# The causal mask of the maximum pass added by VectorE into a scratch, with slots in threes and the stages around it reordered

**Profile.** The page is one execution under the profiler, slowest core; times in us unless marked ns, Lnnn a source line. Parts: engine busy times, 40 slices in busy tenths (PEclk is TensorE's granted clock), DMA queues, the critical chain, the costliest instruction groups (busy, mean ns, idle before and its releaser), DMA issues.

```text
span 2620.1 us, 57354 instructions; the slowest of 8 cores (2610.0 to 2620.1 us)
## 1 busy us (share of the span) xinstructions
PE 2391.4 (91%) x20232; PEld 1409.2 (54%) x20232; DVE 1208.7 (46%) x2456; ACT 1328.5 (51%) x2177; POOL 147.7 (6%) x160
## 2 busy tenths in 40 slices
PE   3699999569999999999999999999999999997684
PEld 2356643126666666666666666666644444444341
DVE  0011135336666666666666666666502111123454
ACT  0012234228888878888887888877710000006532
POOL 1000025500000000000000000000001010000000
PEclk9799999759999999999999999999999999998887
DMA  9987870300000000000000000000056665470112
GB/s 156 160 144 130 133 117 1 65 2 2 2 2 2 2 2 2 2 2 2 2 2 2 2 2 2 2 2 2 2 113 139 147 133 110 103 143 24 73 65 96
DMA packets 31515, 137.30 MB, mean 52 GB/s; under 512 B 3472, under 2 KB 7952, under 8 KB 21264
## 3 DMA queue, kind: packets, MB, share of 16 engines
q0 software_dynamic: 17168, 99.76, 22.4%
q1 hardware_dynamic: 14080, 33.88, 3.7%
HBM read 216.59 MB, written 16.78 MB: 89 GB/s over the span
## 4 chain that ended last, share of the span: by engine, by line
PE 86%; ACT 4%; DMA 3%; DVE 3%; issue 2%; another core or an unknown queue 1%; POOLq 0%; POOL 0%; DVEq 0%; ACTq 0%; SPq 0%
PE psE L698 16%; PE s L572 12%; PE pv L590 10%; PE s L543 10%; PE s L559 7%; PE psK L464 5%; PE psO L477 5%; PE wk L509 5%; PE psC L640 4%; PE psY L764 3%; PE s L569 3%; PE wk L500 2%; PE s L542 2%; DMA x<-x_r 2%; DVE st L1162 1%
## 5 line engine op out<-in xcount | busy, mean ns | idle before, releaser
L1067 DVE TENSOR_REDUCE pm<-s 128x1 f32<-128x512 f32 x1152 | 761.4, 687 | 416.2 <-PE s L543 407.0
L895 ACT ACTIVATE P<-s,consts 128x512 bf16<-128x512 f32 x1152 | 729.8, 685 | 121.4 <-PE s L572 108.9
L590 PE MATMUL pv<-Vx,P 128*128 128x129 bf16 x4608 | 449.6, 220 | 0.0
L698 PE MATMUL psE<-wo,Q 128*128 128x512 bf16 x2048 | 444.0, 380 | 5.5 <-DMA wo<-wo_r 4.5
L543 PE MATMUL s<-K,Q 128*128 128x512 bf16 x1152 | 441.4, 384 | 4.3 <-DVE pm L1067 4.0
L572 PE MATMUL s<-Q,K 128*128 128x128 bf16 x4608 | 377.4, 220 | 0.0
L590 PEld LDWEIGHTS pv<-Vx,P 128*128 128x128 bf16 x4608 | 329.4, 97 | 77.4 <-issue 0.3
L572 PEld LDWEIGHTS s<-Q,K 128*128 128x128 bf16 x4608 | 280.4, 98 | 132.9 <-issue 102.8
L698 PEld LDWEIGHTS psE<-wo,Q 128*128 128x128 bf16 x2048 | 200.7, 98 | 248.5 <-issue 8.3
L559 PE MATMUL s<-mrow,wsh 2*128 2x512 bf16 x1152 | 235.1, 384 | 0.3 <-ACT P L895 0.2
L901 ACT ACTIVATE mv<-mv,consts 128x1 f32<-128x1 f32 x8 | 2.3, 283 | 440.8 <-DVE mv L1109 440.8
(11 more groups left out here) (120 smaller groups left out, 1859.0 us busy)
## 6 DMA issues: line engine op xcount, KB each, us to landing
x<-x_r POOLq DMA_DIRECT2D x32, 1024.0 KB, 22.8
wo<-wo_r POOLq DMA_DIRECT2D x32, 1024.0 KB, 8.6
xres<-x_own SPq DMA_DIRECT2D x16, 1024.0 KB, 9.8
out<-x SPq DMA_DIRECT2D x32, 512.0 KB, 3.0
wqa<-wqa_r POOLq DMA_DIRECT2D x4, 2048.0 KB, 100.9
wqb<-wqb_r POOLq DMA_DIRECT2D x4, 2048.0 KB, 23.7
A<-A_r POOLq DMA_DIRECT2D x32, 128.0 KB, 8.5
B<-B_r POOLq DMA_DIRECT2D x4, 1024.0 KB, 17.3
```

The source lines that it names most:

```text
L590: mm = pe.matmul(out, v["P"][n % RING][:, b * 128:(b + 1) * 128], v["Vx"][h % 2][:, kb * VSTRIDE:kb * VSTRIDE + 129], start=(kb == 0), sto ...
L698: mm = pe.matmul(p[f"psE{t}"][:], v["Q"][:, h * 1024 + t * 128:h * 1024 + t * 128 + 128], v["wo"][k % 3][:, j * 512:(j + 1) * 512], start= ...
L895: act.activation(v["P"][n % RING], v["p"][f"s2_{n % 3}"][:], AF.Exp, scale=v["scale"]).then_inc(s["ex"], 1)
L1067: dve.reduce_max(pm[:, t * 8 + g:t * 8 + g + 1], v["p"][f"s1_{n % 2}"][:], axis=AX).then_inc(s["mx"], 1)
```

**Old kernel.**

| what | value |
|---|---|
| median of 3 runs | 2624.77 us (2621.99 to 2689.92) |
| the profiled execution: its time, span of the slowest core | 2621.6 us, 2620.1 us |
| busy: PE, DVE, ACT, POOL | 2391.4, 1208.7, 1328.5, 147.7 us |
| busy share of the span: PE, DVE, ACT, POOL | 91%, 46%, 51%, 6% |
| mean granted TensorE clock, 8 cores | 0.954 to 0.957 |
| PE's idle time before its first product, released by the load of amask | 29.5 us |
| chain that ended last: PE, ACT, DMA, DVE | 86%, 4%, 3%, 3% |

**Computes.**

```python
q = rmsnorm(x @ wq_a.T, q_ln) @ wq_b.T                 # 1024 latent -> 32 heads x 128
ckv, k_pe = split(x @ wkv_a.T, 256, 64)
k_nope, v = split(rmsnorm(ckv, kv_ln) @ wkv_b.T)       # per head: 64 and 128
q_pe, k_pe = rope(q_pe), rope(k_pe)                    # k_pe is shared by all heads
scores = einsum('bqhd,bkhd->bhqk', q_full, k_full) * scale
scores = where(causal, scores, finfo.min)
attn = softmax(scores); out = einsum(attn, v) @ wo.T
x = layernorm(x + out)
sc = (x @ Wq.T) @ keys.T;  gate = softmax over the 16 largest of 64
x = layernorm(x + 2.0 * ((x @ A.T) * gate) @ B.T)
```

**Patch.**

- In the maximum pass, the product of the identity with the mask (L542, on the 8 diagonal slots of each head) goes. VectorE adds the mask to the bank s1 into a scratch `ms` in SBUF instead, and takes the maximum of the scratch; the bank is free after the addition.
- TensorE and ScalarE go through the slots of a head in threes in place of pairs: three shifts (on the row groups 0, 32 and 64), three scores, then three times product with V, maximum scores and work units. The places of the units are as before. The ring of exponentials has 12 buffers (14 before), and mrow one buffer (2 before).
- K and V units of the first head run within the projection of the last 16 heads of Q; the load of wkvb and two copies into K move ahead of the barrier, and buffers move for that.
- In the first stage TensorE does not wait for the constants before its first product; key block 1 comes after the first own product, and x block 1 is loaded after wqa.
- In the feed-forward part, the transposes of tile t+1 and the product with the router keys go into the long product of tile t, ScalarE's order is changed, and VectorE does the gate of tile t before the second addition of tile t-1.

```diff
-    v["pe_scr"] = m("pe_scr", 192 * KB, 2 * KB)
-    v["a_scr"] = m("a_scr", 194 * KB, 4 * KB, F32)
-    v["b_scr"] = m("b_scr", 198 * KB, 2 * KB)
+    v["pe_scr"] = m("pe_scr", 1 * KB, 2 * KB)
+    v["a_scr"] = m("a_scr", 180 * KB, 4 * KB, F32)
+    v["b_scr"] = m("b_scr", 6 * KB, 2 * KB)
 
...
-        [(136 + 8 * i) * KB for i in range(4)] + [184 * KB + 512, 192 * KB + 512])]
-    v["Vx"] = [m(f"Vx{i}", 168 * KB + 8448 * i, 8448) for i in range(2)]
+        [136 * KB, 184 * KB + 256] + [(128 + 8 * i) * KB for i in range(2, 6)])]
+    v["Vx"] = [m("Vx0", 192 * KB + 256, 8448), m("Vx1", 176 * KB, 8448)]
...
-    v["mrow"] = [m("mrow0", 200 * KB + 512, 2 * KB), m("mrow1", 16 * KB, 2 * KB)]
+    v["mrow"] = m("mrow", 200 * KB + 512, 2 * KB)
+    v["ms"] = m("ms", 22 * KB, 2 * KB, F32)
...
-RING = 14
+RING = 12
 LAG = 5
...
 def work_units():
 
 
+
     order = []
     for b in range(8):
-        order += [((-1, b), "k", b), ((-1, b), "v", b)]
-        if b == 3:
-            order.append(((-1, b), "m", 0))
-    order += [((-1, 8), "k", 8 + b) for b in range(4)]
+        order += [((-1, 16 + 2 * b), "k", b), ((-1, 17 + 2 * b), "v", b)]
+    order.append(((-1, 35), "m", 0))
+    order += [((-1, 36 + b), "k", 8 + b) for b in range(4)]
     nk, nv = 12, 8
...
-FRONT = [("kv", 0), ("kv", 1), ("tk", 0), ("own", 0), ("tk", 1), ("tq", 0), ("own", 1)]
-for _g in range(2, 8):
-    FRONT += [("kv", _g), ("tq", _g - 1), ("own", _g), ("tk", _g)]
+FRONT = []
+for _g in range(8):
+    FRONT += [("kv", _g)] + [("tq", _g - 1)] * (_g > 0) + [("own", _g), ("tk", _g)]
 FRONT += [("tq", 7)]
...
     for q in range(4):
-        pool_x(pool, d, v, s, 1, q)
-    for q in range(4):
         pool.dma_start(v["wqa"][:, q * 8192:(q + 1) * 8192],
                        d["wqa_r"][:, q * 8192:(q + 1) * 8192]).then_inc(s[f"wqa{q}"], 16)
+    for q in range(4):
+        pool_x(pool, d, v, s, 1, q)
...
+    for c in range(2):
+        pool.dma_start(v["wkvb"][c], d["wkvbT"][c * 128:(c + 1) * 128, :]).then_inc(s["wkvb"], 16)
...
-    for c in range(2):
-        pool.dma_start(v["wkvb"][c], d["wkvbT"][c * 128:(c + 1) * 128, :]).then_inc(s["wkvb"], 16)
...
     bank = v["p"][f"s1_{n % 2}"][:]
-    if g == t:
-        pe.matmul(bank, v["idn16"], v["amask"], start=True, stop=False)
     pe.matmul(bank, v["Q"][:, h * 1024 + t * 128:h * 1024 + t * 128 + 128],
-              v["K"][h % 6][:, g * 512:(g + 1) * 512], start=(g < t), stop=True).then_inc(s["s1"], 1)
+              v["K"][h % 6][:, g * 512:(g + 1) * 512], start=True, stop=True).then_inc(s["s1"], 1)
...
-    r = n % 4 * 32
-    m = v["mrow"][h % 2][r:r + 2, t * 128:(t + 1) * 128]
+    r = n % 3 * 32
+    m = v["mrow"][r:r + 2, t * 128:(t + 1) * 128]
     pe.matmul(v["p"][f"s2_{n % 3}"][:].rearrange("p (b q) -> p b q", q=128), v["wsh"][r:r + 2, :],
               m.rearrange("p q -> p () q").broadcast_to((2, 4, 128)), start=True, stop=False,
               tile_position=(r, 0))
@@ -595,8 +595,6 @@
 
 def pe_program(pe, v, s):
     p = v["p"]
-    pe.wait_ge(s["const"], 7 * 16)
-
 
     for ph, g in FRONT:
         if ph == "kv":
@@ -604,9 +602,10 @@
         elif ph == "own":
             pe_own(pe, v, s, g)
         elif ph == "tk":
+            pe.wait_ge(s["const"], 7 * 16)
             pe.wait_ge(s["kv_cn"], 4 * (g + 1))
             pe.wait_ge(s["kv_kp"], g + 1)
-            if X_EV[ph, g] >= 2:
+            if g >= 1:
                 pe.wait_ge(s["x_ev"], X_EV[ph, g] - 1)
             if g >= 1:
                 pe.wait_ge(s["tk_ev"], g)
@@ -651,33 +650,31 @@
                                v["b_scr"][o:o + 64, hh * 512:(hh + 1) * 512],
                                start=True, stop=True, tile_position=(o, o))
             mm.then_inc(s["q_rot"], 1)
+
+        for unit in WORK.get((-1, n), []):
+            if n == 16:
+                pe.wait_ge(s["wkvb"], 32)
+            pe_work(pe, v, s, unit)
     stage_end(pe, s, 1)
 
 
-    pe.wait_ge(s["wkvb"], 32)
     pe.wait_ge(s["kinit_k"], 2)
-    for b in range(8):
-        for unit in WORK[-1, b]:
-            if unit[0] != "m":
-                pe_work(pe, v, s, unit)
-        for g in range(b + 1):
-            pe_maxima(pe, v, s, 0, LAST[b] - b + g)
-        for unit in WORK[-1, b]:
-            if unit[0] == "m":
-                pe_work(pe, v, s, unit)
-    for unit in WORK[-1, 8]:
-        pe_work(pe, v, s, unit)
+    for t in range(NT):
+        for g in range(t + 1):
+            pe_maxima(pe, v, s, 0, LAST[t] - t + g)
+        for unit in WORK.get((-1, 32 + t), []):
+            pe_work(pe, v, s, unit)
     pe.wait_ge(s["kinit_p"], 4)
     pe.wait_ge(s["nm"], 16)
     for h in range(H + 1):
-        for i in range(0, NS if h < H else 10, 2):
-            for j in (i, i + 1):
+        for i in range(0, NS if h < H else 9, 3):
+            for j in (i, i + 1, i + 2):
                 if h < H:
                     pe_shift(pe, v, s, h, j)
-            for j in (i, i + 1):
+            for j in (i, i + 1, i + 2):
                 if h < H:
                     pe_scores(pe, v, s, h, j)
-            for j in (i, i + 1):
+            for j in (i, i + 1, i + 2):
                 if 0 <= h * NS + j - LAG < H * NS:
                     pe_weighted(pe, v, s, h * NS + j - LAG)
                 if h + 1 < H:
@@ -703,26 +700,24 @@
 
     pe.wait_ge(s["fw"], 34 * 16)
     pe.wait_ge(s["e_ev"], 64)
-    pe_turn(pe, v, s, 0)
+    for q in range(4):
+        pe_turn(pe, v, s, 0, q)
     for t in range(8):
-        if t + 1 < 8:
-            pe_turn(pe, v, s, t + 1)
         pe_down(pe, v, s, t)
         if t >= 1:
             pe_up(pe, v, s, t - 1)
     pe_up(pe, v, s, 7)
 
 
-def pe_turn(pe, v, s, t):
-
-    for q in range(4):
-        pe.wait_ge(s["n1"], t * 4 + q + 1)
-        if t * 4 + q >= 2:
-            pe.wait_ge(s["t_ev"], t * 4 + q - 1)
-        for b in range(8):
-            mm = pe.transpose(v["p"][f"psT{q % 2}"][:, b * 128:(b + 1) * 128],
-                              v["x1"][t][:, (q * 8 + b) * 128:(q * 8 + b + 1) * 128], v["idn16"])
-        mm.then_inc(s["t_mm"], 1)
+def pe_turn(pe, v, s, t, q):
+
+    pe.wait_ge(s["n1"], t * 4 + q + 1)
+    if t * 4 + q >= 2:
+        pe.wait_ge(s["t_ev"], t * 4 + q - 1)
+    for b in range(8):
+        mm = pe.transpose(v["p"][f"psT{q % 2}"][:, b * 128:(b + 1) * 128],
+                          v["x1"][t][:, (q * 8 + b) * 128:(q * 8 + b + 1) * 128], v["idn16"])
+    mm.then_inc(s["t_mm"], 1)
 
 
 def pe_down(pe, v, s, t):
@@ -741,9 +736,13 @@
     for kc in range(32):
         mm = pe.matmul(p[f"psZ{t % 2}"][:], xT[:, kc * 128:(kc + 1) * 128], v["A"][kc],
                        start=(kc == 0), stop=(kc == 31))
-    mm.then_inc(s["z_mm"], 1)
-    pe.wait_ge(s["q_ev"], t + 1)
-    pe.matmul(p["psQ"][:, 128:192], v["qrT"], v["keys"], start=True, stop=True).then_inc(s["sc_mm"], 1)
+        if kc == 31:
+            mm.then_inc(s["z_mm"], 1)
+        if kc % 8 == 7 and t + 1 < 8:
+            pe_turn(pe, v, s, t + 1, kc // 8)
+        if kc == 15:
+            pe.wait_ge(s["q_ev"], t + 1)
+            pe.matmul(p["psQ"][:, 128:192], v["qrT"], v["keys"], start=True, stop=True).then_inc(s["sc_mm"], 1)
 
 
 def pe_up(pe, v, s, t):
@@ -785,41 +784,49 @@
             act.wait_ge(s["q_rope"], n - 1)
         act.copy(v["pe_scr"][pe_], acc[pe_, :]).then_inc(s["q_pe"], 1)
         act.copy(v["Q"][nope, h * 1024:(h + 1) * 1024], acc[nope, :]).then_inc(s["q_cp"], 1)
+        for unit in WORK.get((-1, n), []):
+            act_work(act, v, s, unit)
     stage_end(act, s, 1)
 
     act.wait_ge(s["kinit_d"], 2)
-    for b in range(9):
-        for unit in WORK[-1, b]:
+    for t in range(NT):
+        for unit in WORK.get((-1, 32 + t), []):
             act_work(act, v, s, unit)
     for h in range(H + 1):
-        for i in range(0, NS if h < H else 10, 2):
-            for j in (i, i + 1):
+        for i in range(0, NS if h < H else 9, 3):
+            for j in (i, i + 1, i + 2):
                 if h < H:
                     act_weights(act, v, s, h, j)
-            for j in (i, i + 1):
+            for j in (i, i + 1, i + 2):
                 for unit in WORK.get((h, j), []):
                     act_work(act, v, s, unit)
     stage_end(act, s, 2)
 
     for t in range(3):
         act_norm1(act, v, s, t)
-    act_turned(act, v, s, 0)
+        if t == 0:
+            for q in range(4):
+                act_turned(act, v, s, 0, q)
     for t in range(8):
-        if t + 1 < 8:
-            act_turned(act, v, s, t + 1)
         act.wait_ge(s["q_mm2"], t + 1)
         if t >= 1:
             act.wait_ge(s["sc_mm"], t)
         act.copy(v["qrT"], p["psQ"][0:16, 0:128]).then_inc(s["q_ev"], 1)
+        if t + 1 < 8:
+            act_turned(act, v, s, t + 1, 0)
+            act_turned(act, v, s, t + 1, 1)
+        act_router(act, v, s, t)
+        if t + 3 < 8:
+            act_norm1(act, v, s, t + 3)
+        if t + 1 < 8:
+            act_turned(act, v, s, t + 1, 2)
+            act_turned(act, v, s, t + 1, 3)
```

(47 more changed lines are left out.)

**After the run.** Run time went up by 2.8%.

The changed kernel takes 2697.91 us (median of 3 runs, 2696.8 to 2698.32) against 2624.77 us; the ratio is 1.0281, with a 95% interval of 1.0258 to 1.0304. The profiled execution has a span of 2696.4 us.

What follows compares the result with a forecast made beforehand. The prediction took TensorE to bound attention (busy 1313 of 1314 us) and summed savings of 10 + 50 + 20 + 50 = 130 us to 2495 us, range 2415 to 2565; faster 0.88, within 2% 0.09, slower 0.03.

Steps and rivals of the forecast that it cites:

- 10 in the heads: Attention heads: eight groups of 2.97 us and 17 us for four give 40.8 us per head against 41.1, 10 us saved.
- 120 elsewhere: Outside the heads: 50 us before the first head, 20 at the start, 50 in the last window.
- what VectorE's second pass costs: Masked slots: 256 additions of 0.69 us, about 177 us on VectorE's 872 us busy, stay under the stage's length.
- The rival that the prediction named: Masked slots: VectorE held two passes, two s1 banks; 4 us per head costs 130 us, 2625 us, no gain (within 2%: 0.09).
- four groups with two work units: Heads: the second unit needs bank wk, copied out only after three exponentials; 3.8 to 4.6 us each, 17 us for four.
- The other eight: Heads: the remaining groups of three per head, at 2.97 us each.
- The mask product: Maximum pass on TensorE: 0.21 us each, 8 per head, 54 us in all.
- From the projection to the first head: Window 488 to 586 us: PE waits for wkvb and VectorE; keys and values made earlier save 50 us.
- The feed-forward part: Last window of 270 us: ScalarE's second norm no longer stands ahead of the gated copy, 50 us saved.
- At the start: First stage: PE waits 29.5 us for a mask; loads bound the stage, so 20 us saved.

**Why the prediction was wrong.**

The forecast was 2495 us (2415 to 2565) and faster; measured were 2697.91 us, slower by 2.8%. The forecast saved 130 us: 10 in the heads and 120 elsewhere. Elsewhere came 89. The heads, in place of 10 us shorter, came out 165 longer (1323 to 1488 us). A head has 36 slots; a slot is one block of scores, a tile of 128 queries against 512 keys, and in 8 slots part of the keys is masked. A work unit is a piece of other work (keys or values of a later head, transposes) that TensorE does between slots through one shared PSUM bank, which ScalarE copies out.

**The main cause.** Two parts of the change each make TensorE wait inside a head, and their costs nearly add. Taking the slots in threes costs 101 to 117 us of heads: with pairs and otherwise the same kernel, the whole took 2590 us instead of 2698 with the mask added by VectorE, 2531 instead of 2634 with it on TensorE, 2484 instead of 2600 with none in the maximum pass. Adding the mask on VectorE instead of TensorE costs 57 us of heads in pairs and 64 in threes. With both undone and all else kept the kernel took 2531 us. So the change is -89 us for the reordered rest, about +103 for the threes and +64 for VectorE's mask.

**The step that failed first: what VectorE's second pass costs.** The prediction added 256 additions of 0.69 us to VectorE's busy time, saw 177 more on 872 within a stage of over 1300 us, and took the cost as nothing. Measured against a kernel with no mask in the maximum pass, they cost 105 us in pairs and 96 in threes. VectorE never was full (1028 of 1488 us busy); what counts is when its result comes. The addition and the maximum of one slot are serial (687 and 686 ns), and three things wait behind them: the third maximum product of a group, for one of two banks; the transposes of the maxima, for the last masked slot of the half and three short operations behind it (TensorE idle for 1.42 us, once a head); and the banks of the product with V, which VectorE frees late. The cost lies only in slots 0 to 17, where five of the eight masked slots and the first half's maxima are: 3.45 us a head in pairs and 3.2 in threes, and nothing in slots 18 to 35. The rival that the prediction named, VectorE held for two passes with only two banks, was a part of this mechanism; it was priced at 4 us a head and measured at 3.4 in pairs and 3.2 in threes.

**What the threes cost: the mechanism was right, the size was not.** The prediction said that a group ends only when three exponentials are done, and that four groups with two work units take 3.8 to 4.6 us, 17.0 in all. In threes without any mask in the maximum pass these four take 4.39, 4.41, 4.49 and 4.70 us, 18.0 in all. The other eight were forecast at 2.97 us and took 3.25 on average (2.89 to 3.89), so the head has 44.0 us instead of 40.8. Added up over the heads, the forecast of 1313 us missed the measured 1488 by 175: 79 of them are these group times, 96 the additions. The first of the eight (3.89 us) also waits for VectorE to free the bank of its own first maximum, 0.44 us of idle time. In slots 12 to 14 (3.59 us, against 3.23 for slots 18 to 20 with the same work) the three shifts start about 0.2 us apart behind the transposes, and the next product comes 0.72 us after the first of them instead of 0.36; why they start apart is open. And the forecast compared 40.8 with 41.1, the stage's window divided by 32; the fair comparison is with pairs that are also spared the mask product, 40.2 us. Where each group has one unit (slots 30 to 35) threes are faster, 6.17 against 6.42 us; where every second has two (slots 24 to 29) they are slower, 7.58 against 6.84. Three of the waits a head are of the second unit for ScalarE's copies of the first, 73 of 100 us of idle time in 1100 us. That units cause it is read from these waits and from one run: with the transposes of the maxima moved from slot 11 to 14, the group that they left fell from 5.27 to 3.48 us and the one that they joined took 5.40 us at full clock, where without them and at full clock it took 3.58. No run spread all units singly.

**What was not in the sum: the clock.** In 22 of the 32 heads of the changed kernel's slowest core the granted clock falls to 1.2 GHz for about 3.4 us right behind the wait of 1.42 us for the transposes of the maxima (0.67 on average over the 5.14 us behind it, 0.97 over all heads). The heads with a fall take 47.5 us and those without 45.9, so the falls cost about 35 us of the 96 above. With these transposes three slots later, the wait is split into 0.54 and 0.63 us, the clock stays at 1.00, a head takes 45.8 us and the whole 2660 us, 38 less. The Trainium skill, "TensorE: Matmul & The Clock Gate", section "A second HAM failure mode: psum-queue depth-cycling", tells of a clock that swings when TensorE pauses between groups of products; the changed kernel agrees with it at a repeated wait of 1.42 us, while the kernel in threes without a mask, with waits up to 1.2 us, kept 1.00. What decides whether a given wait of 1.42 us is followed by a fall (nine were not) is open.

**What came as forecast.** The mask product: 0.21 us each, 54 us in all, was right for a TensorE that is full; in pairs, taking it away gave 48 us. From the projection to the first head, 50 us were forecast and 51.8 gained (93.1 to 41.3 us), though the units moved into the projection of Q made that stage 6 us longer.

**What came in part.** The feed-forward part gave 36 of 50 us: TensorE's wait for ScalarE's gated copy, which the new order was to remove, fell from 42.0 to 26.1 us and did not vanish. At the start twenty us were forecast and 4 gained (the first stage's products end at 349.9 us instead of 354.1). The first product comes at 18.4 us instead of 29.5, but what it gains is waited for behind it: TensorE waits 36.7 us for x and 33.4 for wqa, against 5.3 and 25.5 before. Loads bound that stage, as the prediction said; the first product's wait was not the price of it.

**What to carry to other kernels.**

Price work that moves to another engine by the result that the bounding engine waits for last, not by the free share of busy time: 177 us of additions on an engine that was 66% busy in the stage cost 105 us in pairs and 96 in threes. A larger group saves switches but needs all of its buffers emptied at once. Here the first unit of a group had the shared bank without a wait and the second waited up to 1.2 us for it; count the uses before making the group longer. When a change has several parts, compare each with the version that has all the others, or one part's loss hides another's gain (here 2531 us, and 2484 without a mask, in a change that ended at 2698).

**What the runs showed that was not expected.**

A single wait of 1.42 us per head, in a stage where TensorE is otherwise nearly full, was followed by half clock for about 3.4 us in 22 of 31 heads, at a cost of about 1.6 us each. Waits of 0.85 to 1.2 us, three a head, never were in the kernel in threes without a mask.

Three two-row products on different row groups cost no more than two when they start together: 0.33 us to the next product (1044.50 to 1044.83 us in the changed kernel), against 0.32 for two in the kernel before (1002.84 to 1003.16 us). In other groups the third starts late, and it is then 0.39 us (1000.03 to 1000.42).

```profile
1000.03 0.46 PE L559 MATMUL s<-mrow,wsh 2*128 2x512 bf16 x3
...
1000.42 0.62 PE L572 MATMUL s<-Q,K 128*128 128x128 bf16 x8
...
1044.50 0.39 PE L559 MATMUL s<-mrow,wsh 2*128 2x512 bf16 x3
1044.83 0.34 PE L572 MATMUL s<-Q,K 128*128 128x128 bf16 x3
```
